# Two attentions of a four-image hybrid network on one NeuronCore: who makes the bfloat16 parts of queries and keys

## The chip, the cores and the metric

The kernel runs on one core of a Trainium2 chip, in one launch. The metric is the time of one execution in microseconds (us) on the device. Every number below comes from runs on that chip or from one execution that the hardware profiler recorded. The engines are called by their names: TensorE (PE in the rows; PEld is its loading of weights), VectorE (DVE), ScalarE (ACT), GpSimd (POOL) and SyncE (SP), which issues DMAs.

## What is computed

The input is x, four images of 32 x 32 pixels and 64 channels, float32. The network has four layers: a state-space scan in four directions (layer 0), an attention (layer 1), a linear attention with a mixture of experts (layer 2), and a causal attention with a second mixture of experts (layer 3). The change touches the two attentions with 1024 x 1024 scores for each image. Cut to the core:

```python
# layer 1, after a group normalisation: h is (4, 1024, 64)
q, k, v = split(h @ w_qkv + b_qkv)          # in another order in the weights
attn = softmax(scale * q @ k.T, axis=-1)
x = x + (attn @ v) @ w_out + b_out
# layer 3, after a layer normalisation: t is (4, 1024, 64)
W = (t @ WQ.T) @ (t @ WK.T).T / sqrt(64)
M = where(W == 0, 0, tril(ones))
e = exp(W - max(W, -1)) * M
t = t + (e / (sum(e, -1) + 1e-9)) @ (t @ WV.T)
```

## The kernel before

All five engines run programs written out by hand, in an order that the source fixes; they wait for each other on counting semaphores (`S["..."]`), and an engine does nothing behind a wait until it is fulfilled. The function `attention(f, ...)` stands once in the program of VectorE, ScalarE and TensorE and is called with f = 0 for layer 1 and f = 1 for layer 3. GpSimd's share is the loops around `copy_keys`.

An image is 1024 queries (8 tiles of 128) against 1024 keys. Scores are products of float32 precision made from bfloat16: each query and key is split into a first part (rounded to bfloat16), a second part (the rest, rounded) and a third part (the rest of the rest). Since a channel vector has only 64 entries, two parts share the 128 partitions: `q_parts` and `k_parts` hold first parts, second parts, copies of them and third parts in their lower (`lo`) and upper (`hi`) halves, and TensorE makes the scores of a tile in six products (line 1774).

The way to the parts of an image b before the change is this. TensorE projects queries and keys into PSUM: images 1 and 2 in whole, images 3 and 4 in four quarters, one after each of the first four tiles of the image two earlier (`project_quarter`). ScalarE brings them to SBUF as float32 (`raw`, into `q_raw` and `k_raw`). VectorE rounds the keys and subtracts (`key_parts`: `k_rest`), rounds the queries, copies the lower half and subtracts in the upper (`query_parts`: `q_rest`), and GpSimd copies the upper half of the rounded keys (`copy_keys`). ScalarE rounds both rests (`second_parts`), and VectorE makes the third parts (`third_parts`). For the next image this is spread over the tiles of the current one: VectorE does `key_parts` after tile 1, `query_parts` after tile 2, `third_parts` after tile 4; ScalarE does `second_parts` after tile 3.

For each tile i of an image the engines do the following.

- TensorE: scores of tile i + 1 (or of the next image's tile 0), turning of tile i's weights (line 1791), product of tile i - 1's turned weights with the values (line 1805), then a quarter projection where there is one. After tile 7 the product of tile 7 follows.
- VectorE: the row maximum of the next scores (line 737) and a copy of the turned weights, first 512 columns, out of PSUM (line 764). In layer 3, ahead of these, it multiplies the diagonal block with the mask (line 747) and the exponentials with "score is not zero", summing rows (line 748), which gives the weights.
- ScalarE: the exponential of tile i + 1 (line 1402 in layer 1, 1397 in layer 3), then the copy of the turned weights' last 512 columns (line 1416). In layer 3 only i + 1 blocks of 128 columns are computed and copied.

At the end of an image VectorE scales the product by the inverse row sums (line 775) and adds it to x (line 778). In layer 1 GpSimd also splits the weights of layer 3's experts (`split_weights`, five of eight calls lie here), each from a piece that SP loads and to pieces that SP stores; a call waits for the stores of the one before. During image 1 of layer 1 VectorE scales layer 2's weights (line 835) after tile 5.

Of the kernel before, what the change touches and what calls it, by code (L numbers as in the profile page):

```python
# [72 lines left out]
def hybrid_kernel(nc, d, out):  # L73

    with ExitStack() as ctx:
# [8 lines left out]
        def banks(first, n=2, rows=P):  # L84
# [184 lines left out]
          up_ready silu_ready prod_ready down_done yT_ready yT_made y_turned y_made summed layer1_dve layer1_pe out_mm""".split()  # L269
# [240 lines left out]
        def _(dve):  # L510
# [192 lines left out]
            def attention(f, aside):  # L703
# [3 lines left out]
                def raw_in(b, keys_only):  # L707

                    return f * RAWS + (b + 1 if b < 2 else 2 + QUARTERS * (b - 2) + (2 if keys_only else QUARTERS))

                def key_parts(b):
                    h, cols = b % 2, slice(b * L, (b + 1) * L)
                    dve.wait_ge(S["qk_raw"], raw_in(b, True))
                    if b >= 2:

                        dve.wait_ge(S["qk2_part"], f * B + b - 1)
                    nc.vector.tensor_copy(k_parts[:, 0, cols], k_raw[:, h, :]).then_inc(S["k1_part"], 1)  # L717
                    dve.wait_ge(S["k1_part"], f * B + b + 1)
                    nc.vector.tensor_tensor(k_rest[:, h, :], k_raw[:, h, :], k_parts[:, 0, cols], ALU.subtract)

                def query_parts(b):
                    h, cols = b % 2, slice(b * L, (b + 1) * L)
                    dve.wait_ge(S["qk_raw"], raw_in(b, False))
                    nc.vector.tensor_copy(q_parts[0][:, cols], q_raw[:, h, :]).then_inc(S["q1_part"], 1)
                    dve.wait_ge(S["q1_part"], f * B + b + 1)
                    nc.vector.tensor_copy(q_parts[1][lo, cols], q_parts[0][lo, cols])
                    nc.vector.tensor_tensor(q_rest[hi, h, :], q_raw[hi, h, :], q_parts[0][hi, cols], ALU.subtract).then_inc(S["qk_rest"], 1)

                def third_parts(b):
                    h, cols = b % 2, slice(b * L, (b + 1) * L)  # L730
                    dve.wait_ge(S["qk2_part"], f * B + b + 1)
                    nc.vector.tensor_tensor(q_parts[1][hi, cols], q_rest[hi, h, :], q_parts[0][hi, cols], ALU.subtract)
                    nc.vector.tensor_tensor(k_parts[lo, 2, cols], k_rest[lo, h, :], k_parts[lo, 1, cols], ALU.subtract).then_inc(S["qk3_part"], 1)
# [45 lines left out]

                key_parts(0)  # L780
                query_parts(0)
                key_parts(1)
                third_parts(0)
# [319 lines left out]
        def _(pool):  # L1103
# [53 lines left out]
            def copy_keys(f, b):  # L1157

                hi, cols = slice(C, P), slice(b * L, (b + 1) * L)
                pool.wait_ge(S["k1_part"], f * B + b + 1)  # L1160
                nc.gpsimd.tensor_copy(k_parts[hi, 2, cols], k_parts[hi, 0, cols]).then_inc(S["qk1_copied"], 1)  # L1161
                pool.wait_ge(S["qk1_copied"], f * B + b + 1)


# [36 lines left out]
            for b in range(B):  # L1201
                copy_keys(1, b)
# [33 lines left out]
        def _(act):  # L1236
# [117 lines left out]
            def attention(f):  # L1354
# [14 lines left out]
                def raw_quarter(b, j):  # L1369

                    act.wait_ge(S["qk_mm"], f * RAWS + 2 + QUARTERS * (b - 2) + j + 1)
                    act.wait_ge(S["qk_rest"], f * B + b - 1)
                    dst = (k_raw, q_raw)[j // 2][:, b % 2, j % 2 * HALF:(j % 2 + 1) * HALF]
                    raw(dst, ps[:, 0, :], j < 2).then_inc(S["qk_raw"], 1)

                def second_parts(b):

                    h, cols = b % 2, slice(b * L, (b + 1) * L)
                    act.wait_ge(S["qk_rest"], f * B + b + 1)
# [3 lines left out]
                for b in range(2):  # L1383
                    act.wait_ge(S["qk_mm"], f * RAWS + b + 1)
                    raw(k_raw[:, b, :], banks(4 * b + 2), True)
                    raw(q_raw[:, b, :], banks(4 * b), False).then_inc(S["qk_raw"], 1)
                second_parts(0)

# [15 lines left out]
                def image(b, more):  # L1404
                    n0 = (f * B + b) * T
                    for i in range(T):
# [4 lines left out]
                        m = max((i + 1) * P - HALF, 0) if f else HALF  # L1411
                        if m:

                            act.wait_ge(S["pT_ready"], n0 + i + 3)
                            act.wait_ge(S["av_ready"], n0 + i + 1)
# [721 lines left out]
```

## Time and profile before

| | us |
|---|---|
| median of 3 runs | 2241.49 |
| lowest, highest run | 2236.99, 2241.74 |
| profiled execution, its time | 2240.0 |
| profiled execution, its span | 2238.2 |
| busy in the span: TensorE, VectorE, GpSimd, ScalarE | 1694.9, 1489.4, 1179.4, 889.6 |

The span runs from the first to the last instruction. Layer 0 takes the first 1015 us of it, layer 1's attention lies at about 1015 to 1208 us, layer 3's at about 1646 to 1817 us. A share of busy time over the whole span mixes stages with different limits, so the stages are read apart: the stretches view gives, for each stretch of time, how long each engine was busy, how many instructions that were, and the clock granted to TensorE as a share of its full speed (1.00 is 2.4 GHz, 0.50 is 1.2 GHz). The timeline lists instructions with their start, duration and tile shapes, with the idle time ahead of them and what ended it in brackets.

### The profile page before, as it was taken

Reading aid. Unit: us, or ns where it says so; the run is one execution under the profiler, and the core shown is the slowest. Engines: PE = TensorE matmul, PEld = TensorE weight load, DVE = VectorE, ACT = ScalarE, POOL = GpSimd, SP = SyncE. Lnnn points to the kernel's source line nnn. Section 1 sums busy time; section 2 is a strip of 40 time slices with the busy share of each in tenths; the row PEclk is TensorE's granted clock in tenths of the full one; section 3 lists DMA queues with packets and bytes.
Section 4 is the critical chain, followed back from the end, with each engine's and each line's share of the span. In section 5 each row is a group of like instructions: output and inputs, shape, how many; then the busy total and the mean of one; then the engine's idle time right before and its main releaser. Section 6 shows DMA issues by size and latency. Waiting matters only on the chain.

```text
span 2238.2 us, 22402 instructions
## 1 busy us (share of the span) xinstructions
PE 1694.9 (76%) x7999; PEld 899.1 (40%) x7999; DVE 1489.4 (67%) x1747; ACT 889.6 (40%) x1163; POOL 1179.4 (53%) x657
## 2 busy tenths in 40 slices
PE   3887788888888788877996692499958860099996
PEld 1222232233222222235775462322435650077774
DVE  5988989898899988974656738722267774033333
ACT  3545655564646454424432110355423230044342
POOL 2988988898888888872350116200000005745653
PEclk7988988898989898888988555699969875599998
DMA  6655555665565555586130001100000000266665
GB/s 154 202 185 199 208 185 193 205 206 175 196 202 194 182 195 186 196 265 174 35 103 1 0 1 35 54 0 0 1 0 1 1 1 26 84 223 237 234 234 158
DMA packets 126881, 287.20 MB, mean 128 GB/s; under 512 B 41818, under 2 KB 74395, under 8 KB 121611
## 3 DMA queue, kind: packets, MB, share of 16 engines
q1 hardware_dynamic: 113818, 222.07, 30.7%
q0 software_dynamic: 12032, 63.37, 8.1%
q8 instruction: 60, 0.98, 0.2%
q10 hardware_dynamic: 928, 0.44, 0.1%
q14 instruction: 43, 0.34, 0.1%
HBM read 251.38 MB, written 36.01 MB: 128 GB/s over the span
## 4 chain that ended last, share of the span: by engine, by line
PE 48%; DVE 24%; POOL 10%; issue 10%; ACT 5%; SPq 2%; DMA 1%; DVEq 0%; POOLq 0%; ACTq 0%
PE ps L1545 13%; PE ps L2012 7%; POOL gbuf L1140 4%; DVE xs L627 4%; PE ps L1938 4%; DVE gbuf L627 4%; PE ps L1805 3%; PE ps L2025 3%; PE ps L1774 3%; PE ps L1956 3%; DVE ps L610 3%; POOL slot_rows L1212 3%; POOL ebuf L1133 2%; PE ps L1791 2%; SPq L416 1%
## 5 line engine op out<-in xcount | busy, mean ns | idle before, releaser
L1545 PE MATMUL ps<-gbuf,ident 128*128 128x512 f32 x1024 | 533.0, 658 | 0.0
L1140 POOL TENSOR_TENSOR gbuf<-xs,c_sb 128x1024 f32<-128x1024 f32 x128 | 300.6, 2355 | 68.0 <-DVE xs L627 67.6
L1140 POOL TENSOR_TENSOR gbuf<-gbuf,c_sb 128x1024 f32<-128x1024 f32 x128 | 300.2, 2355 | 56.7 <-DVE gbuf L627 52.2
L1545 PEld LDWEIGHTS ps<-gbuf,ident 128*128 128x128 f32 x1024 | 200.0, 206 | 270.4 <-issue 259.5
L1545 PE MATMUL ps<-bc,sel 48*128 48x512 bf16 x352 | 119.0, 422 | 178.2 <-DVE xs L627 97.6
L1090 DVE TENSOR_TENSOR sel<-zs,ps 128x512 f32<-128x512 f32 x117 | 80.5, 688 | 246.2 <-PE ps L2012 246.2
L1161 POOL COPY gbuf<-gbuf 64x1024 bf16<-64x1024 bf16 x8 | 16.3, 2035 | 423.7 <-DVE gbuf L717 423.7
L610 DVE TENSOR_TENSOR ps<-ps,du 128x1024 f32<-128x1024 f32 x176 | 213.5, 1213 | 30.0 <-PE ps L1545 29.4
L627 DVE TENSOR_TENSOR_SCAN gbuf<-ebuf,ps 128x1024 f32<-128x1024 f32 x96 | 219.4, 2286 | 12.1 <-ACT ps L1303 0.5
L1303 ACT ACTIVATE ps<-delta,A_neg 128x1024 f32<-128x1024 f32 x80 | 89.3, 1117 | 293.9 <-DVE gbuf L627 196.2
L1303 ACT ACTIVATE ebuf<-delta,A_neg 128x1024 f32<-128x1024 f32 x176 | 192.8, 1136 | 14.9 <-DVE gbuf L627 8.2
L1133 POOL TENSOR_TENSOR ebuf<-du 128x1024 f32<-128x1024 f32 x80 | 188.6, 2357 | 9.6 <-DMA du<-bc_rows 9.6
L627 DVE TENSOR_TENSOR_SCAN xs<-ebuf,ps 128x1024 f32<-128x1024 f32 x80 | 182.8, 2285 | 9.1
L1545 PEld LDWEIGHTS ps<-bc,sel 48*128 48x128 bf16 x352 | 20.3, 97 | 332.2 <-DVE xs L627 146.2
L1228 POOL DMA_INDIRECT pick_rows<-Xpad,pick_ids x78 | 76.7, 983 | 96.8 <-DVE Xpad L1080 84.8
L737 DVE TENSOR_REDUCE rowmax<-ps 128x1 f32<-128x1024 f32 x64 | 78.3, 1223 | 70.9 <-PE ps L1774 70.8
L627 DVE TENSOR_TENSOR_SCAN xs<-ps,ebuf 128x1024 f32<-128x1024 f32 x48 | 109.1, 2274 | 21.2 <-ACT ps L1303 20.1
L1805 PE MATMUL ps<-c_sb,delta 128*128 128x64 f32 x800 | 107.3, 287 | 0.0
L1052 DVE SCALAR_TENSOR_TENSOR du<-ps,b,xin 128x512 f32<-128x512 f32 x32 | 24.0, 751 | 119.5 <-PE ps L1956 119.5
L1805 PEld LDWEIGHTS ps<-c_sb,delta 128*128 128x128 f32 x800 | 100.0, 201 | 0.0
L1532 ACT ACTIVATE zs<-ps 128x512 f32<-128x512 f32 x117 | 69.8, 597 | 75.5 <-PE ps L2012 73.3
L1480 ACT ACTIVATE du<-ps,b 128x512 f32<-128x512 f32 x128 | 80.9, 689 | 29.3 <-PE ps L1938 29.3
(373 smaller groups left out, 3172.5 us busy)
## 6 DMA issues: line engine op xcount, KB each, us to landing
c_sb<-bc_rows SPq DMA_DIRECT2D x256, 512.0 KB, 3.8
du<-bc_rows SPq DMA_DIRECT2D x80, 512.0 KB, 5.6
slot_rows<-blank SPq DMA_DIRECT2D x16, 784.0 KB, 11.0
expert_rows<-w_first SPq DMA_DIRECT2D x32, 192.0 KB, 5.0
Xpad<-in_W SPq DMA_DIRECT2D x8, 704.0 KB, 4.9
b_part_rows<-b_parts SPq DMA_DIRECT2D x16, 192.0 KB, 3.8
expert_rows<-zs SPq DMA_DIRECT2D x16, 192.0 KB, 4.8
xin<-in_x SPq DMA_DIRECT2D x8, 256.0 KB, 6.1
```

The lines of the kernel that those rows point to most:

```text
L610: nc.vector.tensor_tensor(unit_pair(u), unit_pair(u), du[:, u // NS % 2, :], ALU.mult).then_inc(S["dbx_done"], 1)
L627: nc.vector.tensor_tensor_scan(o, a, x, 0.0, ALU.mult, ALU.add).then_inc(S["scan_done"], 1)
L737: nc.vector.tensor_reduce(rowmax[:, i:i + 1], banks(2 + 2 * (i % 2)), AX.X, ALU.max, negate=True).then_inc(S["max_ready"], 1)
L1090: nc.vector.tensor_tensor(h_tile[n % 4], s_tile[n % 2], ps[:, 3 + n % 2, :], ALU.mult).then_inc(S["prod_ready"], 1)
L1133: nc.gpsimd.tensor_tensor(dA[:, u % RING, :], b_wide[:, n % 2, :], du[:, u // NS % 2, :], ALU.mult).then_inc(S["pool_dbx"], 1)
L1140: nc.gpsimd.tensor_tensor(hc[:, u % RING, :], hs[u % RING], c_sb[:, u % RING, :], ALU.mult).then_inc(S["hc_ready"], 1)
L1303: nc.scalar.activation(dst, delta[:, u // NS % 2, :], ACT.Exp, scale=A_neg[:, u % NS:u % NS + 1]).then_inc(S["dA_ready"], 1)
L1480: nc.scalar.activation(h2buf[:, c % 4, :], ps[:, c % 4, :], ACT.Gelu, bias=b1_2[:, at:at + 1]).then_inc(S["h3_ready"], 1)
L1545: last = mm(ps[0:n, first + h, :], lhsT, rhs[:, h * HALF:(h + 1) * HALF], start=start, stop=stop, **kw)
L1805: last = mm(ps[:, 1, i * C:(i + 1) * C], PT[:, i % 2, m * P:(m + 1) * P], vS[:, b * T + m, :], start=(m == 0), stop=(m == blocks - 1))
L1938: last = mm(ps[:, c % 4, :], w2_parts[:, part, w], (xC if part == 2 else xA)[:, x], start=(part == 0), stop=(part == 2))
L2012: last = mm(ps[:, 1 + 2 * m + n % 2, c * SLOTS:(c + 1) * SLOTS], w[:, part, m, at:at + P], x[:, SLOTS:2 * SLOTS] if part == 2 else x[:, 0: ...
```

## The change

VectorE keeps the whole split for image 1 only (`first_image_parts`). For images 2 to 4:

- ScalarE reads the projections twice from PSUM: once as float32 into `q_raw` and `k_raw` as before, once rounded straight into the first parts. For image 2 this is in whole, behind the second parts of image 1; for images 3 and 4 by quarters.
- GpSimd does the rest in a new function, `far_parts`: a first block of two copies and two subtractions (`far_rest` counts it), a wait for ScalarE's second parts, and a second block of two subtractions, the third parts (`far_parts` counts it). In layer 1 these stand ahead of the weight splits of each image, in layer 3 alone.
- ScalarE's `second_parts` move from after tile 3 to after tile 4 (image 1) or tile 5 (images 2 and 3) and wait for `far_rest`.
- TensorE's first scores of images 2 to 4 wait for `far_parts`.
- In layer 3 ScalarE copies all of the turned weights, and VectorE none.

```diff
# VectorE
-                def key_parts(b):
...
-                def query_parts(b):
...
-                def third_parts(b):
...
+                def first_image_parts():
...
-                        dve.wait_ge(S["pT_ready"], n0 + i + 3)
-                        dve.wait_ge(S["av_ready"], n0 + i + 1)
-                        m = min((i + 1) * P, HALF) if f else HALF
-                        nc.vector.tensor_copy(PT[:, i % 2, 0:m], ps[:, 6, 0:m]).then_inc(S["ev_dve"], 1)
-                        if more and i == 1 and b:
-                            key_parts(b + 1)
-                        if more and i == 2:
-                            query_parts(b + 1)
-                        if more and i == 4:
-                            third_parts(b + 1)
+                        if not f:
+                            dve.wait_ge(S["pT_ready"], n0 + i + 3)
+                            dve.wait_ge(S["av_ready"], n0 + i + 1)
+                            nc.vector.tensor_copy(PT[:, i % 2, 0:HALF], ps[:, 6, :]).then_inc(S["ev_dve"], 1)
# GpSimd
+            def far_parts(f, b):
+
+                lo, hi = slice(0, C), slice(C, P)
+                h, cols = b % 2, slice(b * L, (b + 1) * L)
+                pool.wait_ge(S["qk_raw"], f * RAWS + (2 if b == 1 else 2 + QUARTERS * (b - 1)))
+                if b == 2:
+                    pool.wait_ge(S["qk3_part"], f + 1)
+                step(nc.gpsimd.tensor_copy(k_parts[hi, 2, cols], k_parts[hi, 0, cols]))
+                step(nc.gpsimd.tensor_tensor(k_rest[:, h, :], k_raw[:, h, :], k_parts[:, 0, cols], ALU.subtract))
+                step(nc.gpsimd.tensor_tensor(q_rest[hi, h, :], q_raw[hi, h, :], q_parts[0][hi, cols], ALU.subtract))
+                nc.gpsimd.tensor_copy(q_parts[1][lo, cols], q_parts[0][lo, cols]).then_inc(S["far_rest"], 1)
+                pool.wait_ge(S["far_rest"], f * (B - 1) + b)
+                pool.wait_ge(S["qk2_part"], f * B + b + 1)
+                step(nc.gpsimd.tensor_tensor(q_parts[1][hi, cols], q_rest[hi, h, :], q_parts[0][hi, cols], ALU.subtract))
+                nc.gpsimd.tensor_tensor(k_parts[lo, 2, cols], k_rest[lo, h, :], k_parts[lo, 1, cols], ALU.subtract).then_inc(S["far_parts"], 1)
+                pool.wait_ge(S["far_parts"], f * (B - 1) + b)
-            for b, splits in enumerate(((), (0,), (1, 2), (3, 4))):
-                copy_keys(0, b)
+            copy_keys(0)
+            for b, splits in enumerate(((0,), (1, 2), (3, 4))):
+                far_parts(0, b + 1)
                 for q in splits:
                     split_weights(q)
# ScalarE
-                    dst = (k_raw, q_raw)[j // 2][:, b % 2, j % 2 * HALF:(j % 2 + 1) * HALF]
-                    raw(dst, ps[:, 0, :], j < 2).then_inc(S["qk_raw"], 1)
+                    half = slice(j % 2 * HALF, (j % 2 + 1) * HALF)
+                    raw((k_raw, q_raw)[j // 2][:, b % 2, half], ps[:, 0, :], j < 2)
+                    first = (k_parts[:, 0, :], q_parts[0])[j // 2]
+                    raw(first[:, b * L + j % 2 * HALF:b * L + (j % 2 + 1) * HALF], ps[:, 0, :], j < 2).then_inc(S["qk_raw"], 1)
...
                 second_parts(0)
+                raw(q_raw[:, 1, :], banks(4), False)
+                raw(k_parts[:, 0, L:2 * L], banks(6), True)
+                raw(q_parts[0][:, L:2 * L], banks(4), False).then_inc(S["qk_raw"], 1)
...
+                        at, m = (0, (i + 1) * P) if f else (HALF, L)
+                        act.wait_ge(S["pT_ready"], n0 + i + 3)
+                        act.wait_ge(S["av_ready"], n0 + i + 1)
+                        nc.scalar.activation(PT[:, i % 2, at:m], banks(6)[:, at:m], ACT.Copy).then_inc(S["ev_act"], 1)
...
-                        if more and i == 3:
+                        if more and i == (5 if b else 4):
                             second_parts(b + 1)
# TensorE
-                    if i == 0:
-                        pe.wait_ge(S["qk3_part"], f * B + b + 1)
-                        pe.wait_ge(S["qk1_copied"], f * B + b + 1)
+                    if i == 0 and b == 0:
+                        pe.wait_ge(S["qk3_part"], f + 1)
+                        pe.wait_ge(S["qk1_copied"], f + 1)
+                    if i == 0 and b:
+                        pe.wait_ge(S["far_parts"], f * (B - 1) + b)
```

## Rows read from the trace of the kernel before

**Rows 1.** Stretches, layer 3's images: length, busy (count) per engine, clock, DMA share, GB/s.

```profile
1666.00:1708.10 42.10, 37.73 (x207) 25.40 (x208) 28.14 (x48) 11.76 (x19) 0.00 (x0) 0.87 0.00 1
1708.10:1747.10 39.00, 32.83 (x198) 21.74 (x199) 30.60 (x51) 11.40 (x18) 2.03 (x1) 0.96 0.00 1
1747.10:1787.20 40.10, 31.34 (x190) 22.80 (x191) 30.63 (x52) 9.23 (x14) 2.03 (x1) 0.87 0.00 1
1787.20:1816.40 29.20, 25.37 (x179) 18.32 (x176) 22.33 (x43) 6.98 (x11) 0.00 (x0) 1.00 0.00 1
```

**Rows 2.** Waits, layer 3 then layer 1: us in total, times, longest us.

```profile
PE ps L1791 <- DVE delta L748: 22.8, 18, 2.7
...
DVE rowmax L737 <- PE ps L1774: 53.9, 26, 3.7
```

**Rows 3.** Timeline of VectorE, layer 1, images 3 and 4: start us, us, what.

```profile
1128.75 1.23 DVE L737 TENSOR_REDUCE rowmax<-ps 128x1 f32<-128x1024 f32 x1 [1.42 <-PE ps L1774]
...
1159.47 1.23 DVE L737 TENSOR_REDUCE rowmax<-ps 128x1 f32<-128x1024 f32 x1 [2.50 <-PE ps L1774]
...
1172.86 1.23 DVE L737 TENSOR_REDUCE rowmax<-ps 128x1 f32<-128x1024 f32 x1 [1.42 <-PE ps L1774]
...
1197.99 1.22 DVE L737 TENSOR_REDUCE rowmax<-ps 128x1 f32<-128x1024 f32 x1 [2.49 <-PE ps L1774]
```

**Rows 4.** One line's instructions, line 733: ns shortest/median/longest.

```profile
L733 DVE TENSOR_TENSOR gbuf<-du,gbuf x8: 1216/1218/2278, 1038.0 to 1769.3; 64x1024 bf16<-64x1024 f32 x8
```

**Rows 5.** Timeline of VectorE, start of layer 1.

```profile
1036.19 1.77 DVE L732 TENSOR_TENSOR sel<-du,bc 64x1024 bf16<-64x1024 f32 x1 [0.20 <-ACT bc L1381]
1037.98 2.28 DVE L733 TENSOR_TENSOR gbuf<-du,gbuf 64x1024 bf16<-64x1024 f32 x1
```

**Rows 6.** Timeline of TensorE, a quarter projection in layer 3.

```profile
1719.40 1.12 PE L1727 MATMUL ps<-ebuf,w_qk 64*128 64x512 f32 x2
```

**Rows 7.** Timelines of ScalarE and TensorE, layer 3, image 4.

```profile
1804.98 1.01 ACT L1397 ACTIVATE delta<-ps,rowmax 128x896 f32<-128x896 f32 x1 [2.42 <-DVE rowmax L737]
...
1808.47 1.53 PE L1805 MATMUL ps<-c_sb,delta 128*128 128x64 f32 x12
```

**Rows 8.** One line's instructions, line 1172, a subtraction of GpSimd.

```profile
L1172 POOL TENSOR_TENSOR ebuf<-Xpad,w_first x8: 2854/2890/3714, 1039.3 to 1407.5; 128x1408 f32<-128x1408 f32 x8
```

**Rows 9.** Timeline of GpSimd, first instruction of a weight split in layer 1.

```profile
1156.53 1.36 POOL L1171 CAST w_first<-Xpad 128x1408 bf16<-128x1408 f32 x1 [8.01 <-DMA expert_rows<-zs]
```

**Rows 10.** Timeline of ScalarE, layer 1, image 3: exponential of tile 6, copy of tile 5.

```profile
1156.41 1.11 ACT L1402 ACTIVATE delta<-ps,rowmax 128x1024 f32<-128x1024 f32 x1 [5.51 <-DVE rowmax L737]
...
1157.52 0.59 ACT L1416 ACTIVATE delta<-ps 128x512 f32<-128x512 f32 x1
```

**Rows 11.** One line's instructions, line 1380, a second part.

```profile
L1380 ACT ACTIVATE gbuf<-du x8: 1046/1052/1060, 1034.0 to 1763.3; 128x1024 bf16<-128x1024 f32 x8
```

**Rows 12.** Chain that ended last: start us, us, what; first scores of layer 1's image 4.

```profile
1162.43 1.33 PE ps L1774 x6
```

**Rows 13.** Stretches, layer 3, image 1.

```profile
1690.00:1693.00 3.00, 0.49 (x4) 0.30 (x4) 2.95 (x6) 0.00 (x0) 0.00 (x0) 1.00 0.00 0
1693.50:1699.30 5.80, 5.80 (x27) 4.22 (x26) 3.17 (x6) 1.28 (x2) 0.00 (x0) 0.55 0.00 0
```

**Rows 14.** Line 747, then timelines of GpSimd and VectorE, layer 3, image 2.

```profile
L747 DVE TENSOR_TENSOR delta<-delta,tri x32: 276/293/1125, 1670.8 to 1809.9; 128x128 f32<-128x128 f32 x32
...
1715.48 2.03 POOL L1161 COPY gbuf<-gbuf 64x1024 bf16<-64x1024 bf16 x1 [51.91 <-DVE gbuf L717]
...
1716.53 1.12 DVE L747 TENSOR_TENSOR delta<-delta,tri 128x128 f32<-128x128 f32 x1
```

**Rows 15.** Timeline of VectorE, layer 1, image 1: scaling of layer 2's weights.

```profile
1072.44 2.19 DVE L835 TENSOR_SCALAR W<-W,ln_g 128x256 f32<-128x256 f32 x8
```

**Rows 16.** Timeline of GpSimd and VectorE in layer 0.

```profile
699.39 4.68 POOL L1140 TENSOR_TENSOR gbuf<-xs,c_sb 128x1024 f32<-128x1024 f32 x2
700.70 1.21 DVE L610 TENSOR_TENSOR ps<-ps,du 128x1024 f32<-128x1024 f32 x1
```

More of the change, by code:

```diff
@@ L268, in hybrid_kernel @@
           tile_in0 tile_in1 tile_in2 tile_in3 y_out0 y_out1 y_out2 y_out3 turned_x xT_made
-          up_ready silu_ready prod_ready down_done yT_ready yT_made y_turned y_made summed layer1_dve layer1_pe out_mm""".split()
+          up_ready silu_ready prod_ready down_done yT_ready yT_made y_turned y_made summed far_rest far_parts layer1_dve layer1_pe out_mm""".split()
         S = {n: sem(n) for n in names}
@@ L729, in third_parts @@
-                def third_parts(b):
[L730 to L733, printed above, removed]
+                def first_image_parts():
+                    cols = slice(0, L)
+                    dve.wait_ge(S["qk_raw"], f * RAWS + 1)
+                    nc.vector.tensor_copy(k_parts[:, 0, cols], k_raw[:, 0, :]).then_inc(S["k1_part"], 1)
+                    dve.wait_ge(S["k1_part"], f + 1)
+                    nc.vector.tensor_tensor(k_rest[:, 0, :], k_raw[:, 0, :], k_parts[:, 0, cols], ALU.subtract)
+                    nc.vector.tensor_copy(q_parts[0][:, cols], q_raw[:, 0, :]).then_inc(S["q1_part"], 1)
+                    dve.wait_ge(S["q1_part"], f + 1)
+                    nc.vector.tensor_copy(q_parts[1][lo, cols], q_parts[0][lo, cols])
+                    nc.vector.tensor_tensor(q_rest[hi, 0, :], q_raw[hi, 0, :], q_parts[0][hi, cols], ALU.subtract).then_inc(S["qk_rest"], 1)
+                    dve.wait_ge(S["qk2_part"], f * B + 1)
+                    nc.vector.tensor_tensor(q_parts[1][hi, cols], q_rest[hi, 0, :], q_parts[0][hi, cols], ALU.subtract)
+                    nc.vector.tensor_tensor(k_parts[lo, 2, cols], k_rest[lo, 0, :], k_parts[lo, 1, cols], ALU.subtract).then_inc(S["qk3_part"], 1)
@@ L1155, in step, with copy_keys @@
                 pool.wait_ge(S["w_step"], n_step[0])
[L1157 to L1162, printed above, removed]
+            def copy_keys(f):
+                hi = slice(C, P)
+                pool.wait_ge(S["k1_part"], f + 1)
+                nc.gpsimd.tensor_copy(k_parts[hi, 2, 0:L], k_parts[hi, 0, 0:L]).then_inc(S["qk1_copied"], 1)
+                pool.wait_ge(S["qk1_copied"], f + 1)
+            def far_parts(f, b):
[13 more added lines that the diff above has]
+                pool.wait_ge(S["far_parts"], f * (B - 1) + b)
             def split_weights(q):
@@ L1200, in _ @@
                 split_weights(q)
-            for b in range(B):
-                copy_keys(1, b)
+            copy_keys(1)
+            for b in range(1, B):
+                far_parts(1, b)
             pool.wait_ge(S["attended_in"], 2 * B)
@@ L1371, in raw_quarter @@
                     act.wait_ge(S["qk_mm"], f * RAWS + 2 + QUARTERS * (b - 2) + j + 1)
-                    act.wait_ge(S["qk_rest"], f * B + b - 1)
-                    dst = (k_raw, q_raw)[j // 2][:, b % 2, j % 2 * HALF:(j % 2 + 1) * HALF]
-                    raw(dst, ps[:, 0, :], j < 2).then_inc(S["qk_raw"], 1)
+                    if b == 2:
+                        act.wait_ge(S["qk_rest"], f + 1)
+                    else:
+                        act.wait_ge(S["far_rest"], f * (B - 1) + b - 2)
+                    half = slice(j % 2 * HALF, (j % 2 + 1) * HALF)
+                    raw((k_raw, q_raw)[j // 2][:, b % 2, half], ps[:, 0, :], j < 2)
+                    first = (k_parts[:, 0, :], q_parts[0])[j // 2]
+                    raw(first[:, b * L + j % 2 * HALF:b * L + (j % 2 + 1) * HALF], ps[:, 0, :], j < 2).then_inc(S["qk_raw"], 1)
                 def second_parts(b):
                     h, cols = b % 2, slice(b * L, (b + 1) * L)
-                    act.wait_ge(S["qk_rest"], f * B + b + 1)
+                    if b:
+                        act.wait_ge(S["far_rest"], f * (B - 1) + b)
+                    else:
+                        act.wait_ge(S["qk_rest"], f + 1)
                     nc.scalar.activation(k_parts[:, 1, cols], k_rest[:, h, :], ACT.Copy)
@@ L1785, in turn @@
                     pe.wait_ge(S["weights_ready"], n + 3)
-                    pe.wait_ge(S["ev_dve"], n + 1)
-                    if blocks > BT:
-                        pe.wait_ge(S["ev_act"], copied(b, i) + 1)
+                    if not f:
+                        pe.wait_ge(S["ev_dve"], n + 1)
+                    pe.wait_ge(S["ev_act"], n + 1)
                     for m in range(blocks):
@@ L1796, in values @@
                     blocks = i + 1 if f else T
-                    pe.wait_ge(S["ev_dve"], n + 2)
-                    if blocks > BT:
-                        pe.wait_ge(S["ev_act"], copied(b, i) + 2)
+                    if not f:
+                        pe.wait_ge(S["ev_dve"], n + 2)
+                    pe.wait_ge(S["ev_act"], n + 2)
                     if i == 0:
```

29 lines of the change are left out of this document (3 added, 26 removed).

## The prediction, made before the changed kernel was run

> **What bounds the kernel now.** I read the stretches view first, one row for each image of an attention, then who waited for whom, then the timelines. The change touches only the two attentions, 1015 to 1208 us (layer 1) and 1646 to 1817 us (layer 3); what lies between is a serial chain that it doesn't enter.
>
> In layer 3 the four images take 42.1, 39.0, 40.1 and 29.2 us [rows 1]. The fourth has no next image to prepare: that is what an image costs when VectorE splits nothing. TensorE waits there for VectorE's masked weights, 22.8 us in 18 waits [rows 2]. In layer 1 the row maximum waits for TensorE's scores instead, 53.9 us in 26 waits [rows 2]: images 1, 2 and 4 are bound by TensorE, and VectorE's splits lie in its idle time. Only image 3 is held up by them. From its second row maximum to its eighth it needs 1159.47 - 1128.75 = 30.7 us, image 4 for the same six tiles 1197.99 - 1172.86 = 25.1 [rows 3]. There VectorE's splits meet GpSimd's weight split: a subtraction of 1.22 us reaches 2.28 beside GpSimd [rows 4].
>
> **The change part by part.** *Start of an attention.* VectorE no longer splits image 2's keys ahead of its own third parts, and GpSimd's second key copy moves behind them. In layer 1 the two third parts took 1.77 + 2.28 us beside GpSimd [rows 5] and should take 2 x 1.22 [rows 4]: -1.6 us. In layer 3 the second was already short: -0.6. ScalarE's three extra full-width copies of image 2 run while VectorE makes third parts and TensorE the first scores: nothing.
>
> *Splits off VectorE.* Layer 1, image 3: 30.7 - 25.1, so -5.6. Images 1 and 2 there: 0, since TensorE sets their pace. In layer 3 an image without splits costs 29.2; images 1 and 2 still project four quarters of a later image, 1.05 us of TensorE each (1.12 with its modelled tail) [rows 6]: 29.2 + 4.2 = 33.4. So image 2 could drop by 5.6 and image 3 by 40.1 - 29.2 = 10.9; image 1, which has a slow start of its own, by about 5.4.
>
> *Copies of turned weights by ScalarE alone (layer 3).* VectorE's copy already lay beside ScalarE's exponential, so image 4 gains nothing. The new copy follows the next exponential and takes up to about 1.1 us (1024 columns, by the 1.01 us of an exponential over 896 [rows 7]); before the exponential after that, ScalarE waits for VectorE's mask, product and row maximum, over 2 us. Nothing. The second ScalarE copy per quarter (some 0.6 to 0.8 us) lies in the same idle time, and the next quarter's projection is a tile away.
>
> *GpSimd's price.* A subtraction of 1408 columns, float32 less bfloat16, takes 2.85 us [rows 8], so 1024 columns some 2.1; a copy or cast of 1408 takes 1.36 [rows 9], so 1.0. The first block of an image is two copies and two subtractions, 6.4 us with gaps; the second block, two subtractions, 4.3. The Trainium skill, "GPSIMD Engine Reference", section 4.1, speaks against the move: it sends elementwise work to VectorE and calls GpSimd about half as fast on two inputs. By its 4497 ns for 2048 float32 columns the second block would be an estimated 4.5, and the sum below 1 us worse.
>
> *A new wait at each image's end.* TensorE's first scores of the next image now wait for GpSimd's second block, which waits for ScalarE's second parts, which ScalarE reaches after the copy of tile 5 (of tile 4 in image 1). Behind that wait TensorE has queued the turning of tile 7 and the products of tiles 6 and 7, and for those waits VectorE's end of image. In layer 1, image 3 of before: the exponential of tile 6 begins at 1156.41, the copy of tile 5 ends at 1158.1 [rows 10]; two second parts of 1.05 [rows 11] end at 1160.2, GpSimd's block at 1164.6; the next scores began at 1162.43 [rows 12]. So they come 2.2 us late, say 2.5 with handovers, after images 2 and 3; after image 1 all is a tile earlier, with 2 us to spare. In layer 3, by image 4's times: exponential of tile 6 to 1805.9, copy 0.8, second parts 2.1, block 4.3, which is 1813.2; the scores would follow the product at 1808.47 + 1.53 = 1810.0 [rows 7]. Late by 3.2 to 3.5 us, again after images 2 and 3.
>
> *The clock after those waits.* In the 3 us to 1693.0 TensorE worked 0.49 us, and from 1693.5 the granted clock was 0.55 for 5.8 us, most of it at the lower level of 1.2 GHz [rows 13]. Such a spell costs about 3 us where TensorE sets the pace. In layer 1 the ends of images 2 and 3 have one already, so nothing is added; in layer 3 I add half, 1.5 for each late end, 0 and 3 being its bounds.
>
> *GpSimd against VectorE.* VectorE's 128-column mask product takes 0.29 us, but 1.12 beside a GpSimd copy of which 1.0 us was left [rows 14]: it waits the instruction out. With blocks of up to 2.1 us in image 1 of layer 3 I follow three such meetings (tile 0 with the first block, tile 6 with the second, tile 7 with the first block of image 3): 1.1 + 1.1 + 1.7, of which some 0.6 vanishes in TensorE's slack: +3.3 of the 5.4 (bounds 0 and 5). In images 2 and 3 the meeting falls into the late handover and costs nothing more. In layer 1 it is the folding of layer 2's weights (eight scalings, 2.19 us [rows 15]) that meets the second block: +1 (0 to 1.5). The residual addition at the ends of images can meet a weight split: +0.5 (0 to 3).
>
> *GpSimd's order in layer 1.* The five weight splits move behind the blocks. Each is 10.3 us (two subtractions of 2.85 [rows 8], three casts and copies of 1.36 and the gaps), and the next waits 8.0 us more for the stores of the one before [rows 9]. SP's queue behind the stores holds only the next split's loads and stores, and the last split ends near 1190, with 65 us before GpSimd is wanted in layer 2. But between blocks two splits and one wait must fit: 10.3 + 8.0 + 10.3 + 6.4 = 35.0 us, and the tiles of image 3 take 35 until ScalarE asks for the first block. +0.5 (0 to 5).
>
> **Sum.** Layer 1: -1.6 - 5.6 + 2.5 + 2.5 + 1 + 0.5 + 0.5 = -0.2. Layer 3: image 1 with the start -0.6 - 5.4 + 3.3 = -2.7; image 2 -5.6 + 3.2 + 1.5 = -0.9; image 3 -10.9 + 3.5 + 1.5 = -5.9; image 4 0: together -9.5. In all -9.7 on the profiled execution of 2240.0 us (span 2238.2): 2230.3. The median of the runs shown, 2241.49, lies 1.5 higher; I take 2231.
>
> **The rivals.** *The handover is in time.* If ScalarE or GpSimd is quicker than the rows say, the four late ends and the clock spells go: -9.7 - 11.7 - 3 = -24.4, 2216. For it: image 1 has 2 us to spare. Against: the deficit is 2 to 3 us, worked out twice. Half way, with no clock spells (-3), the meetings halved (-1.7) and scalings and splits passing free (-2): -16, 2224. *GpSimd becomes the bound of layer 1.* Its 35 us of work meets 35 us of time; each split that meets VectorE or a slower store makes ScalarE wait with the exponentials queued behind. At the 3.7 us that contended subtractions reached [rows 8] this is 4 to 6 us late: -4, 2236, no change. *VectorE's weights are shut out too (slower).* If the product of scores and exponentials, one operand in PSUM and one in SBUF, also has to wait for GpSimd's instruction, each tile under a block loses the rest of one instruction and the whole of the next, some 3 us. In layer 3 some nine tiles lie under the six blocks: 9 x 3 = 27, less the 3.3 counted, on top of -9.7: +14, 2254. It turns the forecast from the fourth such tile on. Against: in the first stage the addition in PSUM with one operand in SBUF takes 1.21 us with GpSimd at work [rows 16], the 1.22 that 1024 columns take elsewhere. The Trainium skill, "SBUF — State Buffer", says the pair of ports is an exclusive lock that VectorE needs for two SBUF inputs or a two-port mode; by that rule the weights pass and the mask waits, and the trace agrees (1.12 against 0.29).
>
> **How the numbers follow.** Forecast, -5 to -14: 0.52. In time or half way: 0.20. GpSimd bound in layer 1, or small losses adding up to no change: 0.18. Weights shut out, or another loss beyond 5 us: 0.10. What a measurement can tell here is about 0.2%, 4.5 us: faster 0.72, same 0.18, slower 0.10. The range takes the bounds of clock, meetings and layer 1's order and both faster cases down to 2217; upward it ends at 2240 and leaves the slower case out.
>
> **What would show it.** Layer 3's images: 39.4, 38, 34, 29 us; layer 1's third some 3 us shorter. First scores of images 3 and 4 waiting for GpSimd's last subtraction by 2 to 3.5 us, and those of image 2 not. Mask products of 1 to 2 us in layer 3, weights unchanged. ScalarE never waiting for GpSimd before its second parts; if it does in image 3 of layer 1, the order of the splits bounds. I am wrong if the scores find the parts ready, or if images 1 to 3 of layer 3 are longer than before.

## The result and the profile after

The changed kernel takes 2250.89 us (median of 7 runs, 2247.18 to 2257.95) against 2238.81 for the kernel before beside it: a ratio of 1.0054, 95% interval 1.0043 to 1.0066. It is slower by 12 us; 2231 was forecast.

The profiled execution took 2249.86 us (span 2248.0), 9.9 more than that of before. The stretches view places it. Layer 1 before, from its first rounding: the start up to the first row maximum, then images 1 to 4, each up to its division (length, busy time with count for PE, PEld, DVE, ACT and POOL, granted clock, DMA share, GB/s):

```profile
1028.90:1043.50 14.60, 7.50 (x42) 5.95 (x43) 11.07 (x10) 4.50 (x5) 10.52 (x5) 0.60 0.34 107
1043.50:1085.30 41.80, 41.25 (x284) 31.11 (x285) 22.68 (x32) 19.55 (x32) 5.20 (x4) 0.98 0.15 47
1085.30:1125.90 40.60, 40.11 (x279) 31.08 (x278) 25.95 (x26) 18.24 (x30) 23.06 (x13) 0.98 0.18 50
1125.90:1170.00 44.10, 41.37 (x274) 33.78 (x274) 26.23 (x26) 15.53 (x26) 23.26 (x13) 0.85 0.31 95
1170.00:1206.20 36.20, 35.82 (x264) 29.74 (x263) 15.13 (x18) 12.43 (x22) 0.00 (x0) 0.93 0.11 41
```

The same stretches after, and under them those of layer 3:

```profile
1026.00:1039.00 13.00, 7.52 (x42) 5.97 (x43) 7.53 (x8) 6.58 (x7) 4.29 (x3) 0.62 0.36 130
1039.00:1094.50 55.50, 44.50 (x281) 35.12 (x282) 29.78 (x27) 22.29 (x36) 24.60 (x15) 0.87 0.12 35
1094.50:1139.90 45.40, 42.84 (x282) 32.03 (x283) 15.98 (x19) 20.86 (x34) 12.60 (x7) 0.93 0.00 1
1139.90:1185.50 45.60, 40.90 (x273) 34.24 (x274) 16.71 (x20) 15.66 (x26) 31.84 (x20) 0.86 0.30 88
1185.50:1221.50 36.00, 35.35 (x263) 29.24 (x263) 15.24 (x19) 12.45 (x22) 9.88 (x6) 0.95 0.31 102
...
1670.00:1682.90 12.90, 5.09 (x16) 2.04 (x13) 7.40 (x7) 7.47 (x8) 4.64 (x3) 0.50 0.00 0
1682.90:1720.70 37.80, 33.38 (x200) 22.06 (x199) 23.85 (x35) 16.59 (x27) 14.28 (x9) 0.94 0.01 1
1720.70:1761.70 41.00, 36.67 (x197) 26.03 (x198) 21.50 (x36) 16.26 (x26) 10.55 (x6) 0.85 0.00 0
1761.70:1797.50 35.80, 31.43 (x191) 21.79 (x191) 20.47 (x36) 12.37 (x18) 4.24 (x2) 0.84 0.00 1
1797.50:1826.80 29.30, 25.40 (x179) 18.35 (x178) 18.31 (x36) 10.00 (x15) 0.00 (x0) 1.00 0.00 1
```

Layer 1 loses 18.2 us (195.5 against 177.3): start -1.6, image 1 **+13.7**, image 2 +4.8, image 3 +1.5, image 4 -0.2. Layer 3 gains 4.0 (160.8 before, from its first rounding at 1655.6 to its last division at 1816.4): start -0.6 and image 1 -1.2 (before: 13.5 us up to the first row maximum at 1669.1, then 39.0), image 2 +2.0, image 3 -4.3, image 4 +0.1 [rows 1]. The rest is 4.4 us shorter without having been touched, 2.9 of it before 1026.0; in the other kernels below that start falls anywhere from 1025.5 to 1030.7, so single profiled executions carry that much of chance, and verdicts go by the timed runs.

What fills image 1 stands in the timelines of VectorE, GpSimd, ScalarE and TensorE after, with one row of the line view (ns shortest/median/longest):

```profile
1067.93 13.91 DVE L813 TENSOR_SCALAR W<-W,ln_g 128x256 f32<-128x256 f32 x8
1081.76 1.21 DVE L724 TENSOR_REDUCE rowmax<-ps 128x1 f32<-128x1024 f32 x1
...
L813 DVE TENSOR_SCALAR W<-W,ln_g x8: 341/1500/3011, 1067.9 to 1081.5; 128x256 f32<-128x256 f32 x8
...
1066.98 2.13 POOL L1155 TENSOR_TENSOR sel<-du,bc 64x1024 bf16<-64x1024 f32 x1 [23.72 <-ACT bc L1385]
1069.19 2.12 POOL L1156 TENSOR_TENSOR gbuf<-du,gbuf 64x1024 bf16<-64x1024 f32 x1
1071.37 1.36 POOL L1165 CAST w_first<-Xpad 128x1408 bf16<-128x1408 f32 x1
1072.81 2.85 POOL L1166 TENSOR_TENSOR ebuf<-Xpad,w_first 128x1408 f32<-128x1408 f32 x1
1075.72 1.36 POOL L1167 CAST w_first<-ebuf 128x1408 bf16<-128x1408 f32 x1
1077.14 1.36 POOL L1168 COPY zs<-w_first 64x1408 bf16<-64x1408 bf16 x1
1078.58 2.84 POOL L1169 TENSOR_TENSOR zs<-ebuf,w_first 64x1408 bf16<-64x1408 f32 x1
...
1083.00 1.11 ACT L1410 ACTIVATE delta<-ps,rowmax 128x1024 f32<-128x1024 f32 x1 [13.86 <-DVE rowmax L724]
...
1084.84 1.51 PE L1795 MATMUL ps<-ident,delta 128*128 128x128 f32 x6 [10.05 <-ACT delta L1422]
...
1084.80:1095.00 10.20, 10.16 (x48) 9.92 (x49) 1.24 (x3) 1.80 (x3) 3.29 (x3) 0.50 0.41 148
```

The fold of layer 2's weights (line 813) takes 13.91 us instead of 2.19 [rows 15]. GpSimd goes from the second block (1155, 1156) straight on into a weight split (1165 to 1169): seven instructions with gaps of less than 0.1 us, and the fold has eight. The row maximum behind it comes at 1081.76, ScalarE stands 13.86 us, TensorE 10.05, and then works 10 us at a granted clock of 0.50 (1.2 GHz).

The other new waits, in the timelines of TensorE and ScalarE, and two stretches behind them:

```profile
1131.24 0.48 PE L1726 MATMUL ps<-ident 128*128 128x1 f32 x2 [2.37 <-POOL gbuf L1156]
1172.93 0.58 PE L1726 MATMUL ps<-ident 128*128 128x1 f32 x2 [3.44 <-POOL gbuf L1156]
1749.57 0.58 PE L1726 MATMUL ps<-ident 128*128 128x1 f32 x2 [3.22 <-POOL gbuf L1156]
1788.75 0.59 PE L1726 MATMUL ps<-ident 128*128 128x1 f32 x2 [3.22 <-POOL gbuf L1156]
...
1166.29 1.06 ACT L1384 ACTIVATE gbuf<-du 128x1024 bf16<-128x1024 f32 x1 [0.96 <-POOL sel L1152]
...
1178.00:1186.00 8.00, 8.00 (x39) 7.72 (x39) 1.05 (x2) 1.28 (x3) 4.95 (x4) 0.50 0.22 41
1752.00:1762.00 10.00, 10.00 (x47) 9.58 (x46) 2.78 (x4) 1.39 (x2) 3.98 (x3) 0.50 0.00 0
```

The four late handovers are there, ahead of the scores of images 3 and 4 of both layers, in the size forecast. Behind the second and the third TensorE works without a pause at 0.50, in the stretches shown for 8 and 10 us.

### The profile page after: what moved, and what is told of

Same layout as the page of the kernel before. It is cut to its first block, busy times and chain, and to the rows that moved or that the text cites. A ratio compares the mean times of both kernels' runs of the same rounds, so it can differ in the third digit from the quotient of the medians.

```text
span 2248.0 us, 22364 instructions
## 1 busy us (share of the span) xinstructions
PE 1696.6 (75%) x7999; PEld 901.0 (40%) x7999; DVE 1445.3 (64%) x1673; ACT 915.3 (41%) x1199; POOL 1225.8 (55%) x687
## 4 chain that ended last, share of the span: by engine, by line
PE 46%; DVE 24%; POOL 12%; issue 9%; ACT 6%; SPq 2%; DMA 1%; DVEq 0%; POOLq 0%; ACTq 0%
PE ps L1551 12%; PE ps L2016 7%; POOL gbuf L1118 4%; DVE xs L627 4%; PE ps L1942 4%; DVE gbuf L627 4%; PE ps L2029 3%; DVE ps L610 3%; PE ps L1960 3%; PE ps L1809 3%; POOL slot_rows L1208 3%; POOL ebuf L1111 2%; PE ps L1782 2%; PE ps L1795 1%; DVE rowmax L724 1%
## 5 line engine op out<-in xcount | busy, mean ns | idle before, releaser
L1139 POOL COPY gbuf<-gbuf 64x1024 bf16<-64x1024 bf16 x2 | 4.1, 2056 | 276.6 <-DVE gbuf L711 276.6
```

## The experiments

Theory A: the fold's meeting with GpSimd, one instruction with one, is the loss. Rival B: the late handovers and the clock behind them. Rival C: ScalarE's longer copies in layer 3. The ratios are to the kernel before on the same chip. Kernels 1 to 4 and 9 ran on one chip, where before took 2239.61 and 2238.78 us, kernels 5 to 8 on another, where it took 2241.22; between the two groups the ratios are the better measure.

| kernel | us | ratio (95%) |
|---|---|---|
| changed | 2250.89 | 1.0054 (1.0043 to 1.0066) |
| 1: fold early | 2234.90 | 0.9979 (0.9970 to 0.9988) |
| 2: 1, and layer 3's handovers early | 2228.89 | 0.9954 (0.9941 to 0.9968) |
| 3: before, fold just ahead of a weight split | 2239.26 | 0.9998 (0.9989 to 1.0007) |
| 4: before, ScalarE's copies alone | 2235.53 | 0.9977 (0.9968 to 0.9986) |
| 5: before, fold inside a weight split | 2249.64 | 1.0037 (1.0024 to 1.0050) |
| 6: 2, and layer 1's handovers early | 2224.20 | 0.9924 (0.9909 to 0.9940) |
| 7: changed, first weight split moved away | 2247.30 | 1.0029 (1.0019 to 1.0039) |
| 8: 2, copies shared again | 2228.26 | 0.9940 (0.9927 to 0.9953) |
| 9: 6, last weight splits behind the gates | 2202.52 | 0.9838 (0.9825 to 0.9852) |

**1. The fold where GpSimd stands still.**

```diff
-                        if i == 5:
+                        if i == 2:
                             aside(b)
```

> The changed kernel with one line moved: VectorE folds layer 2's norm weights after tile 2 of image 1 of layer 1 instead of after tile 5, at a time in which GpSimd stands still (between the first block of image 2's split and the second). Theory A (the fold's eight instructions each wait out one GpSimd instruction, 13.9 us instead of 2.2, and TensorE's clock falls behind it): the fold takes 2.2 to 3 us again, image 1 of layer 1 goes from 55.4 us to 42 to 44, the time falls by 11 to 14 us to 2237 to 2240, level with the kernel before. Rival B (the four late handovers of scores and the low clock behind each carry the loss): the fold may shorten, but the time stays at 2246 or more. Rival C (ScalarE's longer copies of layer 3 carry it): no change, 2249 to 2252.

VectorE's timeline and stretches, images 1 and 3 of layer 1:

```profile
1054.42 2.18 DVE L813 TENSOR_SCALAR W<-W,ln_g 128x256 f32<-128x256 f32 x8
...
1040.80:1082.20 41.40, 39.73 (x279) 30.73 (x282) 18.06 (x26) 22.18 (x36) 17.11 (x10) 0.99 0.01 1
...
1127.70:1169.70 42.00, 36.36 (x269) 29.88 (x274) 16.68 (x20) 15.77 (x26) 30.66 (x19) 0.96 0.30 91
```

The fold is back at 2.18 us and image 1 at 41.4. The time falls by 16 us, 2 more than expected; the kernel is now faster than before by 0.2%. B and C fall as causes of the loss: handovers and copies are unchanged in it. Image 3 went from 45.6 to 42.0 in the same code, with a clock of 0.96 instead of 0.86.

**2. Handovers in time, layer 3**, on kernel 1.

```diff
-                        if more and i == (5 if b else 4):
+                        if more and i == (5 if b and not f else 4):
                             second_parts(b + 1)
```

> The kernel with the early fold, and in layer 3 ScalarE rounds the second parts of images 3 and 4 one tile earlier (after tile 4 instead of tile 5), so that GpSimd's second block is done before TensorE asks for the scores. Theory A adds to this: TensorE's waits of 3.2 us ahead of the first scores of images 3 and 4 of layer 3 go, and with them the stretch of granted clock 0.50 behind image 2 (about 10 us at half speed, which cost some 3 to 4 us); image 2 of layer 3 falls from 41.0 to 36 to 38 us, image 3 from 35.8 to 32 to 34, together 4 to 9 us less than the kernel with the early fold, 2229 to 2236. Rival B (handovers carry the loss of the change): it gains these and the loss of 12 us besides only here. A rival for this step (TensorE has to let the clock rise again in any case, and the next wait, for row maxima, takes the place of the one removed): under 3 us.

Stretches, images 2 to 4 of layer 3:

```profile
1706.40:1741.20 34.80, 30.66 (x194) 20.96 (x196) 22.97 (x36) 16.15 (x26) 10.56 (x6) 1.00 0.00 0
1741.20:1771.60 30.40, 26.82 (x187) 19.33 (x191) 20.38 (x36) 12.25 (x18) 4.25 (x2) 1.00 0.00 1
1771.60:1804.70 33.10, 29.02 (x176) 22.12 (x178) 18.29 (x36) 10.00 (x15) 0.00 (x0) 0.88 0.00 1
```

No wait for GpSimd is left in layer 3, and images 2 and 3 run at a clock of 1.00. They take 65.2 us, less than expected, where kernel 1 took 38.1 + 34.8; image 4 gives back 3.8, at a clock of 0.88. The time falls by 6.0 us, inside the 4 to 9 of A.

**3. The reverse, first try: the fold of the kernel before onto a weight split.**

```diff
-                if b:
+                if b != 1:
                     return
```

> The kernel before with one line changed: the fold of layer 2's norm weights is done after tile 5 of image 2 of layer 1 instead of image 1; there GpSimd is in the middle of a split of expert weights (five instructions of 1.4 to 2.9 us from 1114.0 to 1124.1 in the trace of before), while in image 1 it stood still. Nothing of the change is in it. Theory A: of the eight instructions of the fold three to five wait out a GpSimd instruction each, it takes 7 to 10 us instead of 2.19, the row maxima of tile 7 come 5 to 7 us late, image 2 of layer 1 grows from 40.6 to 46 to 50 us, and the time rises by 4 to 9 us to 2243 to 2248. Rival B or C: the fold stays at 2.2 to 3 us, the time within 0.2% of before.

Timelines of VectorE and GpSimd in this kernel:

```profile
1112.60 3.27 DVE L835 TENSOR_SCALAR W<-W,ln_g 128x256 f32<-128x256 f32 x8
...
1113.56 2.17 POOL L1171 CAST w_first<-Xpad 128x1408 bf16<-128x1408 f32 x1 [7.90 <-DMA expert_rows<-zs]
```

A miss: I had put the fold some 4 us too late. It began 1 us ahead of the split and met its first cast only. Even so one fold instruction took 1.44 us, and the cast 2.17 instead of 1.36 [rows 9]: each held the other up once. On the cause of the 12 us this decides nothing.

**4. The copies alone.** In the kernel before, ScalarE copies all of layer 3's turned weights, as in the change.

```diff
-                        m = min((i + 1) * P, HALF) if f else HALF
-                        nc.vector.tensor_copy(PT[:, i % 2, 0:m], ps[:, 6, 0:m]).then_inc(S["ev_dve"], 1)
+                        if not f:
...
+                            nc.vector.tensor_copy(PT[:, i % 2, 0:HALF], ps[:, 6, :]).then_inc(S["ev_dve"], 1)
...
-                        m = max((i + 1) * P - HALF, 0) if f else HALF
...
+                        at, m = (0, (i + 1) * P) if f else (HALF, L)
...
```

> The kernel before with one part of the change alone: in layer 3 ScalarE copies all of the turned weights, VectorE none. Theory A: VectorE's copies of up to 0.68 us each ran beside TensorE and ScalarE waited for row maxima in any case; -3 to +2 us, 2236 to 2241. Rival C (ScalarE's longer copies delay the exponentials of the next tile and carry the loss of the change): +5 us or more, 2244 to 2250, most of it in the tiles 4 to 7 of each image of layer 3.

Stretches, images 1 and 4 of layer 3:

```profile
1670.90:1706.00 35.10, 31.36 (x194) 21.15 (x199) 24.09 (x40) 14.69 (x23) 0.00 (x0) 0.98 0.00 1
...
1780.20:1813.20 33.00, 28.99 (x176) 22.09 (x178) 18.27 (x35) 10.00 (x15) 0.00 (x0) 0.88 0.00 1
```

Faster by 4.1 us, a little below the range: rival C has the wrong sign. Images 1 to 3 take 35.1, 37.4 and 36.8 us, 3.9, 1.6 and 3.2 less than before; image 4 is 3.8 longer at the lower clock.

**5. The reverse, second try: one tile later.**

```diff
-                        if i == 5:
+                        if i == 6:
                             aside(b)
...
-                if b:
+                if b != 1:
                     return
```

> The kernel before with the fold of layer 2's norm weights after tile 6 of image 2 of layer 1; after tile 5 of that image it had begun 1 us ahead of GpSimd's split of expert weights and met only its first instruction. Now it should begin near 1117, inside the split's subtraction of 2.87 us. Theory A (fold instruction and GpSimd instruction take turns): it waits out the rest of that subtraction, a cast and a copy of 1.36 each and the last subtraction of 2.85, and takes 7 to 9 us instead of 2.19; VectorE's copy of the last turned weights of the image comes 5 to 6 us late, image 2 grows from 40.6 to 45 to 48 us, and the time rises by 4 to 7 us to 2243 to 2247. Rival (the 13.9 us in the changed kernel come from something else of the change, such as GpSimd's second block): the fold stays under 4 us, the time within 0.2% of before.

Timelines of VectorE and GpSimd (the last instruction of the split) in this kernel, and the fold's row in the line view:

```profile
1113.96 8.28 DVE L835 TENSOR_SCALAR W<-W,ln_g 128x256 f32<-128x256 f32 x8
...
1118.20 2.84 POOL L1175 TENSOR_TENSOR zs<-ebuf,w_first 64x1408 bf16<-64x1408 f32 x1
...
L835 DVE TENSOR_SCALAR W<-W,ln_g x8: 340/904/3002, 1114.0 to 1121.9; 128x256 f32<-128x256 f32 x8
```

With nothing of the change in it the kernel before becomes slower by 8.4 us. The fold started in the split's subtraction, and four of its instructions waited out four of GpSimd's (to 1121.0), as A had it; image 2 took 47.7 us instead of 40.6. The time rose more than the 4 to 7 expected; in the profiled execution, 6.2 us longer than before's, images 3 and 4 of layer 3, in unchanged code, took 71.1 us against 69.3.

**6. All handovers in time**, on kernel 2. Second parts after tile 4 everywhere, and GpSimd's splits of expert weights spread otherwise.

```diff
-            for b, splits in enumerate(((0,), (1, 2), (3, 4))):
+            for b, splits in enumerate(((0,), (1,), (2, 3, 4))):
...
-                        if more and i == (5 if b and not f else 4):
+                        if more and i == 4:
                             second_parts(b + 1)
```

> The kernel with the early fold and the early second parts of layer 3, and now in layer 1 as well ScalarE rounds the second parts of images 3 and 4 after tile 4 instead of tile 5; for this GpSimd makes only one split of expert weights instead of two between images 3 and 4, and three behind it. Theory A: TensorE's waits of 2.4 and 3.4 us ahead of the first scores of images 3 and 4 of layer 1 go, and the low clock behind them; image 2 of layer 1 falls from 45.5 to 40 to 42 us, image 3 from 45.9 to 40 to 44; the time falls by 4 to 8 us below the kernel with early second parts in layer 3 alone, to 2221 to 2225. Rival (the clock or the expert weights' splits, which now end later and meet layer 2's normalization, take it back): 2226 to 2231.

Stretches, images 2 and 3 of layer 1:

```profile
1080.50:1122.90 42.40, 41.43 (x277) 32.13 (x282) 16.22 (x20) 20.86 (x34) 21.34 (x13) 0.94 0.15 46
1122.90:1160.70 37.80, 36.84 (x269) 30.72 (x275) 16.86 (x19) 15.54 (x26) 20.08 (x13) 0.93 0.17 51
```

No engine waits for GpSimd's parts any more in images 3 and 4. Image 2 falls from 45.5 to 42.4, a little less than expected, image 3 from 45.9 to 37.8, more than expected, the time by 4.7 us (6.7 by the ratios). This is the change without the fold's meeting and without late handovers: 0.76% faster than before.

**7. How much of it is the weight split?** The changed kernel, fold left in its place, first split moved away.

```diff
-            for b, splits in enumerate(((0,), (1, 2), (3, 4))):
+            for b, splits in enumerate(((), (0, 1), (2, 3, 4))):
```

> The changed kernel with the fold left after tile 5 of image 1, and GpSimd's first split of expert weights moved from behind image 2's parts to behind image 3's; so the fold meets only the two subtractions of the second block. Theory A: the fold waits out these two (to 1071.3 by the changed kernel's times), then runs free, and takes 4.5 to 5.5 us instead of 13.9; image 1 of layer 1 goes from 55.4 to 44 to 46 us, the time falls by 8 to 12 us to 2239 to 2243. It says how much the prediction's own picture (a meeting with the second block alone) would have cost. Rival (the second block alone makes the long fold): the fold stays above 9 us, image 1 above 50 us, the time above 2246.

Timelines of VectorE and GpSimd in this kernel:

```profile
1068.51 10.65 DVE L813 TENSOR_SCALAR W<-W,ln_g 128x256 f32<-128x256 f32 x8
...
1077.46 1.03 POOL L1152 COPY sel<-bc 64x1024 bf16<-64x1024 bf16 x1
```

The expectation missed, and by the fault of the prediction made again: with the split gone GpSimd goes on with image 3's first block (its last copy ends at 1078.49), whose quarters were already there. Six instructions of the fold waited out six of GpSimd's, then two ran free. The numbers of the rival are met (over 9, 50 and 2246 us), its cause isn't: four of the six are not the second block. What the second block alone would cost wasn't run; by these rows its last subtraction ended at 1071.9, and six free scalings of 0.27 us bring the fold to an estimated 5.0 us, 2.8 above 2.19.

**8. The copies shared again**, on kernel 2: the edit of kernel 4 taken back.

```diff
-                        at, m = (0, (i + 1) * P) if f else (HALF, L)
...
+                        m = max((i + 1) * P - HALF, 0) if f else HALF
...
```

> The kernel with the early fold and the early second parts of layer 3, with the other part of the change undone: VectorE and ScalarE share the copies of layer 3's turned weights as before. The copies alone gave 4.1 us on the kernel before. Theory A (VectorE bounds images 1 to 3 of layer 3 with or without the bf16 splits, so each part gives its own): the time rises by 3 to 6 us to 2232 to 2235. Rival (with the splits gone VectorE bounds no longer, and the copies run beside other work): 2228 to 2231.

2228.26 against 2228.89 us, and the intervals of the ratios overlap: the rival holds. The copies give 4 us while VectorE also splits, and nothing measurable once it doesn't. That fits two parts of the change that lift the same bound.

**9. The rule applied elsewhere**, on kernel 6. It is not part of the change. The gates are those of layer 2's mixture of experts.

```diff
+            pool.wait_ge(S["gate_parts_ready"], 1)
             for q in range(5, 2 * PAIRS):
                 split_weights(q)
```

> The kernel with all handovers early, and GpSimd's last three splits of expert weights, which lie beside VectorE's normalization of layer 2 in every kernel so far, held back until VectorE has written that layer's gates; behind them VectorE is busy for 29 us in 100 and TensorE bounds. Theory A (the pairing of one VectorE instruction with one GpSimd instruction holds in any place): in the trace of the kernel with early handovers VectorE's chain from 1357.5 to 1415 holds instructions on 16 columns of 1.2 to 2.7 us beside others of the same line of 0.17, and instructions of 2.3 to 3.8 us that take 1.22 elsewhere; their excess adds up to some 23 us, and nearly all of it lies on the chain of work that ended last. So the time falls by 15 to 23 us to 2201 to 2209. Rival (TensorE and ScalarE, which work beside VectorE from 1370 to 1410, end last there once VectorE is faster, or the splits take as much from the experts' sums later): under 6 us, 2218 or more.

VectorE's timeline in kernel 6 with the GpSimd instruction beside it, then VectorE's in this one:

```profile
1358.96 0.17 DVE L355 SCALAR_TENSOR_TENSOR lnst<-lnst 128x16 f32<-128x16 f32 x1
1359.17 2.71 DVE L353 TENSOR_TENSOR lnst<-lnst 128x16 f32<-128x16 f32 x1
...
1358.98 2.87 POOL L1166 TENSOR_TENSOR ebuf<-Xpad,w_first 128x1408 f32<-128x1408 f32 x1
```

```profile
1358.28 0.17 DVE L355 SCALAR_TENSOR_TENSOR lnst<-lnst 128x16 f32<-128x16 f32 x1
1358.49 0.17 DVE L353 TENSOR_TENSOR lnst<-lnst 128x16 f32<-128x16 f32 x1
```

The time falls by 21.7 us to 2202.52 (by 19 us going by the ratios, as kernel 6 ran on the other chip), inside the expected 15 to 23: the fastest kernel of this study, 1.6% below before. In the profiled executions VectorE finishes the gates' chain (line 932) at 1405.9 instead of 1428.2.

## Why the prediction was wrong

**The step that failed** is one term: "it is the folding of layer 2's weights (eight scalings, 2.19 us) that meets the second block: +1 (0 to 1.5)". It measured 13.7 us in image 1, 11.7 of them the fold itself, and the time fell by 16 when the meeting was taken away (experiment 1) and rose by 8.4 when it was made in the kernel before (experiment 5). Two things were wrong in it. I looked at the block alone, although the same text moves a weight split right behind it; GpSimd's queue gave eight instructions something to meet for 14 us. And I priced the meeting as one wait for a whole group, where each scaling pays for itself. Even with the second block alone the term would be an estimated 2.8 (experiment 7), outside its bounds.

**The same price was right in layer 3.** For image 1 of layer 3 I followed each mask product by itself, in tiles 0, 6 and 7: 1.1 + 1.1 + 1.7 = 3.9 above 0.29. They took 1.20, 1.36 and 2.06, together 3.75 above. And the trace of before had it for short instructions: the 2.28 of [rows 4] lies at the start of the layer (1037.98), but in image 3 a copy that takes 0.42 us at 1032.35 took 2.96 beside GpSimd's weight split. VectorE's timelines, after in layer 3, then before in layer 1:

```profile
1712.42 2.06 DVE L734 TENSOR_TENSOR delta<-delta,tri 128x128 f32<-128x128 f32 x1 [1.18 <-ACT delta L1405]
...
1138.94 2.96 DVE L726 COPY sel<-bc 64x1024 bf16<-64x1024 bf16 x1
```

**What stays open.** With the fold out of the way the change gained 4.7 us (experiment 1), where the sum without the fold's +1 gives 10.7. So some 6 us of the forecast gain are missing besides the fold. No experiment places them; the clock, below, is the likely place, which is argued and not shown. A slip besides: 2230.3 and the 1.5 to the median make 2231.8, not 2231.

**The lock itself** was read rightly from one row [rows 14]. The Trainium skill, "SBUF — State Buffer", section "SBUF: two separate sides", says that whichever side starts first keeps the pair of ports for its whole instruction, and the other one blocks. The rows agree in both directions: in experiment 3 the fold held up a cast (2.17 against 1.36 us), and after the change GpSimd held up the fold (up to 3.01 us against 0.34 for one instruction).

**Late handovers**: 2.37, 3.44, 3.22 and 3.22 us at the four places named, against 2.5, 2.5, 3.2 and 3.5. Right but for the second, which has another cause on top (see the rivals). **Start of an attention**: -1.6 and -0.6, as forecast. **GpSimd's price**: 2.12 and 1.03 us for a subtraction and a copy, as worked out from the weight split's rows; the second block took 4.3. By the Trainium skill's 4497 ns for 2048 float32 columns ("GPSIMD Engine Reference", section 3.1) it would be an estimated 4.5.

**Splits off VectorE**: right in kind and nearly in size where nothing covers it. In experiment 2 images 2 and 3 of layer 3 are 4.2 and 9.7 us shorter than before, against 5.6 and 10.9.

**The clock** was too small a term in this execution. I put 1.5 us behind each late end of layer 3 and nothing in layer 1. After the change image 2 of layer 3 is 2.0 us longer where 0.9 less was forecast, and TensorE works 16 us at 0.50 there (1749.6 to 1766.0), not 5.8 as behind the wait in [rows 13]. But with the early fold the same code, with the same late handovers, gave 38.1 and 34.8 us for images 2 and 3 at 0.90, the forecast 38 and 34: what sets the length of such a spell isn't shown. In layer 1 image 3 was 1.5 longer where some 3 less was forecast, with TensorE at 0.50 for 13 us (1172.9 to 1186.0); with no late handover it was 6.3 shorter (44.1 to 37.8, experiment 6). Image 2 of layer 1 is 4.8 longer, of which 3.1 went with its handover in experiment 6. Layer 3 gained 4.0 instead of 9.5.

**Copies by ScalarE alone**: nothing on top of the splits, as said (experiment 8); alone they are worth 4.1 us (experiment 4), which I had not seen, as I judged by image 4 only.

**The rivals.** The weights (line 735) were not shut out: 291, 758 and 1226 ns shortest, median, longest, as before. GpSimd bounded layer 1 at one place: ScalarE waited for it 0.96 us ahead of the second parts, in image 3, the sign named for the order of the splits (+0.5 in the sum); it is why that handover was 3.44 late and not 2.5. Handover in time did not come by itself; made in experiment 6, with the fold out of the way, it gave 2224. The slower side was reached by a mechanism that I had priced and put on the wrong side of 1.5 us. Most of the signs named came true in a kernel that was slower all the same: none of them looked at the fold. One did speak against the forecast, image 2 of layer 3, longer than before.

## What to carry to other kernels

When work moves to GpSimd, list all that GpSimd runs from that point until its next wait, and every VectorE instruction of the kinds that were stretched in the trace inside that time, unrelated ones too: each costs up to one GpSimd instruction, so many short VectorE instructions in a row are the dearest thing to meet. Move the short ones into a time in which GpSimd waits, or hold GpSimd's bulk work back until VectorE is in no chain; here that was worth 16 and about 20 us for one line each. And where two parts of a change lift the same bound, don't add their gains.

## What the runs showed of the hardware

The meetings come in pairs, and their count and the length of the GpSimd instructions, not the amount of VectorE's work, set the price: a fold of 2.2 us became 3.3, 8.3, 10.7 and 13.9 us with one, four, six and seven GpSimd instructions in its way. An instruction of VectorE on 16 columns waits as long as one on 1024: 0.17 us became 2.71 (experiment 9). Between two GpSimd instructions one short VectorE instruction passed in 0.17 us (1358.96 in kernel 6). Row maxima and sums (TENSOR_REDUCE) were never stretched, from PSUM or from SBUF: the row maximum took 1.21 us at 1081.76 with GpSimd copying, none of the 64 took over 1.23 in any kernel here, and line 694 took 1.22 us in all eight places, GpSimd at work or not.

The same code of layer 1 took 42.0 us for image 3 in experiment 1 and 45.9 in experiment 2, at granted clocks of 0.96 and 0.86, and image 4 of layer 3 took 29.3 us at 1.00 and 31.9 to 33.1 at 0.87 to 0.91. One image carries 3 to 4 us of this, so a forecast for one image in this kernel can't be finer than that.
